# Key features without zero padding, and states summed with 64-column weights by image

## What was changed

The key features lose their zero half: 16 columns a head instead of 32, written by one add in place of four, and their preset to zero goes. The state sum takes each image by itself, with weights of 64 columns (four heads of 16): for each group of heads a 128-row product of the even tile, one of the odd tile, and two 64-row products of the middle tile, one for each image. So the rows of a state are ordered by image, then by head; the block mask `diag` is loaded to fit, in eight small transfers in the second step. In the token stage queries and keys keep zeros in the upper 16 of their 32 columns, preset once, and VectorE writes the features there directly; ScalarE writes only the queries a second time, separated by image in the order of the new state, TensorE transposes them into two other PSUM banks, ScalarE copies them, and the product with the state reads these. Five tiles share memory with others or become bf16.

```diff
-            (self.diag[:], t["diag"]),
...
+        self.diag_loads = [(self.diag[64 * half + 16 * j:64 * half + 16 * j + 16], t["diag"][32 * j:32 * j + 16])
+                           for half in range(2) for j in range(4)]
...
-        k_f = sb("k_features", [128, 2, PT, H, 2 * DH])
+        k_f = sb("k_features", [128, 2, PT, H, DH])
...
                 if n == 2:
+                    load(F.diag_loads, diag_loaded)
...
+                lower, upper = slice(0, 64), slice(64, 128)
+                of_images = ((slice(0, 128), 0, lower, True), (slice(0, 128), 2, upper, True),
+                             (lower, 1, lower, False), (upper, 1, upper, False))
                 for g in range(HG):
-                    for c in range(PT):
-                        last = pe.matmul(state_p[:, g * 4 * VE:(g + 1) * 4 * VE],
-                                         k_f[:, p, c, 4 * g:4 * g + 4, :].rearrange("p a b -> p (a b)"),
-                                         v_f[:, p, c, 4 * g:4 * g + 4, :].rearrange("p a b -> p (a b)"),
-                                         start=(c == 0), stop=(c == PT - 1))
+                    for tokens, c, image, first in of_images:
+                        last = pe.matmul(state_p[image, g * 4 * VE:(g + 1) * 4 * VE],
+                                         k_f[tokens, p, c, 4 * g:4 * g + 4, :].rearrange("p a b -> p (a b)"),
+                                         v_f[tokens, p, c, 4 * g:4 * g + 4, :].rearrange("p a b -> p (a b)"),
+                                         start=first, stop=not first)
...
-            nc.gpsimd.memset(k_f[:], 0.0).then_inc(preset, 1)
...
                     pool.wait_ge(exp_ready, m)
-                    lower, upper = slice(0, 64), slice(64, 128)
-                    for r, c, half in ((slice(0, 128), 0, 0), (slice(0, 128), 2, 1), (lower, 1, 0), (upper, 1, 1)):
-                        last = tt(k_f[r, p, c, :, half * DH:(half + 1) * DH], k_pos[r, c], k_e[r, c], ALU.add)
-                        if r != upper:
-                            steps_p.mark(last)
-                        if r == lower:
-                            steps_p.wait(pool)
-                    last.then_inc(kf_ready, 1)
+                    tt(k_f[:, p], k_pos[:], k_e[:], ALU.add).then_inc(kf_ready, 1)
...
+                    if m == 1:
+                        dve.wait_ge(diag_loaded, 16 * len(F.diag_loads))
                     tt(F.state[:, m - 1, :, 0:VE].rearrange("p (g a) b -> p g a b", g=HG),
                        state_p.rearrange("p (g a b) -> p g a b", g=HG, a=4),
                        F.diag[:].unsqueeze(1).broadcast_to([128, HG, 4, VE]), ALU.mult).then_inc(state_kept, 1)
...
-        qk_sq = sb("qk_sq", [FC, C, 2 * D])
...
+        qk_sq = qk_s[:].rearrange("p c h e -> p c (h e)")
         qk_x = sb("qk_x", [FC, C, 2 * H, DH])
-        qk_e = sb("qk_e", [FC, C, 2 * H, DH])
+        qk_e = qk_n
         qk_f = sb("qk_f", [FC, 2, C, 2 * H, 2 * DH])
+        qs_f = sb("q_by_image", [FC, C, HG, 2, 4 * DH])
...
+        qs_t = sb("q_t_by_image", [128, 2, C, HG, FC])
...
-        junk = sb("junk", [FC, 4, D])
+        junk = sb("junk", [FC, 4, D], BF16)
...
-        xf = sb("xf", [FC, C, D])
+        xf = o
...
+        qs_p = [bank[7], bank[2]]
...
+                    pe.wait_ge(qst_copied, tiles_to(n))
...
-                                         qk_t[:, p, c, 0, g, lo:hi], start=False, stop=True, skip_group_check=True)
+                                         qs_t[:, p, c, g, lo:hi], start=False, stop=True, skip_group_check=True)
...
+                    pe.wait_ge(preset, 2)
                     for c in range(tiles_of(n)):
-                        pe.wait_ge(halved_ready, (n - 1) * 2 + c + 1)
+                        pe.wait_ge(qkf_ready, (n - 1) * 2 + c + 1)
...
+                if s1:
+                    n, p = s1
+                    for c in range(tiles_of(n)):
+                        if c:
+                            pe.wait_ge(qkt_copied, (n - 1) * 4 + 1)
+                        pe.wait_ge(halved_ready, (n - 1) * 2 + c + 1)
+                        for g in range(HG):
+                            last = pe.transpose(qs_p[c][:, g * FC:(g + 1) * FC],
+                                                qs_f[:, c, g].rearrange("p a b -> p (a b)"), ident[:])
+                        last.then_inc(qst_done, 1)
...
-                            last = nc.scalar.activation(qk_f[:, p, c, :, half * DH:(half + 1) * DH], qk_e[:, c], ACT.Copy,
-                                                        scale=odd[:, c, half:half + 1])
+                            last = nc.scalar.activation(qs_f[:, c, :, half, :].rearrange("p g (j e) -> p g j e", e=DH),
+                                                        qk_f[:, p, c, 0:H, 0:DH].rearrange("p (g j) e -> p g j e", g=HG),
+                                                        ACT.Copy, scale=odd[:, c, half:half + 1])
                         last.then_inc(halved_ready, 1)
...
+                        act.wait_ge(qst_done, (n - 1) * 2 + c + 1)
+                        nc.scalar.copy(qs_t[:, p, c].rearrange("p g n -> p (g n)"),
+                                       qs_p[c][:, 0:HG * FC]).then_inc(qst_copied, 1)
...
-            pool.wait_ge(preset, 1)
+            nc.gpsimd.memset(qk_f[:, :, :, :, DH:], 0.0).then_inc(preset, 1)
+            pool.wait_ge(preset, 2)
...
-                        stt(qk_e[:, c], qk_e[:, c], 1.0, qk_x[:, c], ALU.min, ALU.max).then_inc(qkf_ready, 1)
+                        reuse(dve, qkt_done, 4 * n, 8)
+                        stt(qk_f[:, p, c, :, 0:DH], qk_e[:, c], 1.0, qk_x[:, c], ALU.min, ALU.max).then_inc(qkf_ready, 1)
```

More of the change, by code:

```diff
@@ L333, in phase_p @@
         late_constants = s("late_constants_loaded")
+        diag_loaded = s("diagonal_loaded")
         pixels_in = [s(f"pixels_loaded_{i}") for i in range(2)]
@@ L612, in _ @@
             nc.gpsimd.memset(quant.ones[:], 1.0).then_inc(preset, 1)
-            nc.gpsimd.memset(k_f[:], 0.0).then_inc(preset, 1)
             nc.gpsimd.memset(F.state[:, :, :, VE:].rearrange("p m h e -> p (m h) e"), 0.0).then_inc(preset, 1)
-            pool.wait_ge(preset, 9)
+            pool.wait_ge(preset, 8)
             G = [gate[:, i, :] for i in range(6)]
@@ L1043, in phase_a @@
         qkt_copied = s("qk_t_ready")
+        qst_done = s("q_transposed_by_image")
+        qst_copied = s("q_t_by_image_ready")
         st_done = s("scores_done")
@@ L1319, in body @@
                     reuse(act, vf_ready, n, 1)
+                    reuse(act, rope_ready, 2 * n, 2)
                     for c in range(tiles_of(n)):
@@ L1362, in body @@
                     n, p = s1
-                    reuse(act, qkt_done, 4 * n, 8)
                     for c in range(tiles_of(n)):
@@ L1620, in body @@
                     link(stt(r, half, 1.5, r, ALU.add, ALU.mult))
+                    reuse(dve, qkf_ready, 2 * n, 2)
                     for c in range(tiles_of(n)):
@@ L1642, in body @@
                     den_v.wait(dve)
+                    reuse(dve, xft_done, s2[0], 1)
                     for c in range(tiles_of(n)):
```

## The program it belongs to

```python
h = patches @ W + b                                   # 768 -> 192
latent = silu(rmsnorm(layernorm(h)) @ w_comp)         # 128
q, k, v = split(latent @ w_qkv)                       # 12 heads of 16
k_f = elu(rope(rmsnorm(k))) + 1
q_f = elu(rope(rmsnorm(q))) + 1
kv_states = cumsum(k_f * v * gate * dt / df) * df     # 16 x 16 of each head, over the tokens
z_states = cumsum(k_f * dt / df) * df
out = (q_f @ kv_states) / max(q_f . z_states, 1e-5)
h = h + ffn(x + out @ w_proj * silu(latent @ w_outgate))
```

## Where the time went without the edit

| what | before |
|---|---|
| time, median of three runs | 1036.2 us (1034.78 to 1036.84) |
| profiled execution, span of the slowest core | 1029.3 us |
| spans of the eight cores in it | 1014.2 to 1029.3 us |
| PE, DVE, ACT, POOL busy, share of the span | 82%, 71%, 50%, 50% |
| prefix stage | about 0 to 500 us |
| token stage | about 500 to 680 us |

### Its profile

How to read it: one execution, slowest core, us unless ns; L and a number is a source line. 1 busy time by engine, 2 the same in 40 slices (tenths; PEclk the granted TensorE clock), 3 DMA queues, 4 the chain that set the end, 5 groups by cost and what they waited for, 6 DMA issues and landing times. The chain is left out here.

```text
span 1029.3 us, 18428 instructions; the slowest of 8 cores (1014.2 to 1029.3 us)
## 1 busy us (share of the span) xinstructions
PE 844.2 (82%) x6091; PEld 702.9 (68%) x6091; DVE 732.3 (71%) x2338; ACT 511.7 (50%) x1231; POOL 511.1 (50%) x901
## 2 busy tenths in 40 slices
PE   3788999999999999987557999997881883999963
PEld 3676777777777777775545778775671883888852
DVE  2589999999999999997455555754423575677741
ACT  1556666666666666664023244334312770358652
POOL 3155666665566666655456445554304652024434
PEclk9889999999999999996677999997896996599975
DMA  6521222222122222210100010000006410111100
GB/s 185 153 93 47 93 93 93 93 93 88 65 80 92 94 93 93 94 60 1 62 25 7 1 40 24 1 9 9 8 13 160 107 54 27 25 33 26 30 20 20
DMA packets 31241, 61.81 MB, mean 60 GB/s; under 512 B 10353, under 2 KB 24522, under 8 KB 26954
## 3 DMA queue, kind: packets, MB, share of 16 engines
q1 hardware_dynamic: 31146, 60.64, 19.0%
HBM read 56.82 MB, written 3.80 MB: 59 GB/s over the span
## 5 line engine op out<-in xcount | busy, mean ns | idle before, releaser
L435 PE MATMUL banks<-p_w_tok_centred,p_pixels 128*128 128x192 f32 x1152 | 210.3, 334 | 21.9 <-DMA p_pixels<-pre_pixels 21.9
L435 PEld LDWEIGHTS banks<-p_w_tok_centred,p_pixels 128*128 128x128 f32 x1152 | 195.1, 194 | 41.0 <-issue 24.1
L457 PE MATMUL banks<-p_v_weighted,p_k_features 128*128 128x68 f32 x576 | 75.7, 289 | 32.9 <-POOL p_k_features L668 32.9
L457 PEld LDWEIGHTS banks<-p_v_weighted,p_k_features 128*128 128x128 f32 x576 | 71.2, 202 | 40.6 <-POOL p_k_features L668 40.6
L668 POOL TENSOR_TENSOR p_k_features<-p_k_positive_part,p_k_exp 64x192 f32<-64x192 f32 (+1 forms) x128 | 92.2, 740 | 2.5
L444 PE MATMUL banks<-p_w_latent_outputs,p_lat 128*128 128x432 f32 x192 | 77.4, 540 | 4.3 <-DVE p_lat L853 4.3
L643 POOL TENSOR_TENSOR p_k_rotated<-p_k_rotated,p_r_k 128x576 f32<-128x576 f32 x32 | 37.4, 1167 | 82.6 <-DVE p_r_k L922 82.6
L592 ACT ACTIVATE p_below<-p_below 128x1152 bf16<-128x1152 bf16 x62 | 71.9, 1166 | 0.0
L538 ACT ACTIVATE p_junk<-p_xc 128x192 f32<-128x192 f32 x96 | 34.8, 362 | 61.7 <-DVE p_xc L769 61.7
L778 DVE TENSOR_SCALAR p_below<-p_abs_w,p_trial_bits 128x1152 bf16<-128x1152 f32 x62 | 60.6, 978 | 1.1
L1121 PE MATMUL banks<-a_xf_t,f_w_gu 96*128 96x256 f32 (+1 forms) x224 | 53.6, 386 | 4.9 <-DVE a_scores L1528 4.2
(11 more groups left out here) (406 smaller groups left out, 2185.5 us busy)
## 6 DMA issues: line engine op xcount, KB each, us to landing
p_pixels<-pre_pixels SPq DMA_DIRECT2D x32, 1152.0 KB, 5.3
a_pixels<-pixels SPq DMA_DIRECT2D x6, 768.0 KB, 4.6
c_h_in<-h_after_b SPq DMA_DIRECT2D x26, 48.0 KB, 2.2
c_h_res<-h_after_b SPq DMA_DIRECT2D x26, 48.0 KB, 2.2
out<-c_h_new SPq DMA_DIRECT2D x26, 48.0 KB, 2.0
h_after_b<-b_h_new SPq DMA_DIRECT2D x13, 93.8 KB
p_abs_w<-q_w SPq DMA_DIRECT2D x2, 576.0 KB, 10.9
h_after_a<-a_h_new SPq DMA_DIRECT2D x6, 192.0 KB, 2.0
```

The lines of the kernel that those rows point to most:

```text
L435: last = pe.matmul(h_p(n, c), pixels[:, p, k, c * 128:(c + 1) * 128], w_c[:, k, :], start=(k == 0), stop=(k == PIX_T - 1))
L457: last = pe.matmul(state_p[:, g * 4 * VE:(g + 1) * 4 * VE], k_f[:, p, c, 4 * g:4 * g + 4, :].rearrange("p a b -> p (a b)"), v_f[:, p, c, 4 ...
```

## Expected

The prediction took VectorE, partly waiting for GpSimd, to limit the prefix stage, where the change mostly acts. Its sum: 1036.2 - 6 (scale chain) - 2 (last two steps) + 1 (token stage) = about 1029 us, range 1004 to 1038.

## Timing with the edit

The edit saved 2.5% of the run time.

The changed kernel takes 1009.6 us (median; 1007.2 to 1012.7) beside 1036.5 us before: a ratio of 0.9747 (95% interval 0.9722 to 0.9772). The prediction had the direction, and its range of 1004 to 1038 us holds the time, but it forecast a gain of 7 us and 27 were measured. A few executions, two of the four of the first experiment and two of the ten of the last among them, fell into a state in which the cores of one die show a lower granted clock than the others, and are left out of the comparisons.

A forecast was written before the change was run, and what follows sets the result against it.

The forecast's parts named there:

- 0.2 us earlier: Prefix stage: VectorE's scale chain behind the gate's product begins 0.2 us earlier a step, 0.2 x 31 = 6 us gained.
- The side case: Prefix stage: were VectorE not held by the long add, 1.1 us a step would come through, time near 1002 us.
- The last two steps: End of the prefix stage: two steps run without search and wait for the key features; about 2 us gained.
- The token stage: Earlier query and key transposes in seven steps against extra transposes and copies; +1 us altogether, with GpSimd's longer preset.
- The slower case: Comparison and gate's product both wait out longer adds, 0.2 us a step; token steps 1 us later; about 1045 us; slower 0.13.

The follow-up runs named there:

- the first experiment: The changed kernel with its single add kept, but the state sum back at 18 matmul records a step with 128-column weights; 1006.1 and 1011.4 us, midway 1008.7.
- the last: The kernel before, its prefix stage kept, with the token stage of the change; 1036.6 us beside 1036.1 before, ratio 1.000.

## Review

### Why the prediction missed the size

The main cause of the 27 us is that GpSimd writes the key features with one add of 1.41 us instead of four that took 2.87. It holds up VectorE, which sets the step of the prefix stage, for less time: the step fell from 13.72 to 12.91 us. With the single add and weights for the state sum that are 128 columns wide again, the step is 12.91 us; with the four adds and the new 64-column sum it is 13.71 us. So the add carries all of the step's gain, and the 64-column weights, though the sum itself fell from 2.23 to 1.68 us, none: TensorE then waits 0.51 us for VectorE instead.

- That VectorE limits the prefix stage, and that its instructions wait out GpSimd's adds, was right. A product of 36 columns took 1.42 us when an add of GpSimd began 0.03 us ahead of it, and 0.20 us when none ran. This agrees with the Trainium skill, page "SBUF — State Buffer", section "Who interferes with whom": a VectorE instruction with two SBUF inputs, or in a mode that uses both ports, and a GpSimd instruction that reads SBUF block each other whole, in the order of issue.
- That the second comparison of the quantile search (1152 columns) would lose by the longer add, and this 36-column product, one of the gate's, be free, was right too: 1.15 us became 1.96, and 1.42 became 0.20. These two give 0.41 us of the 0.81 a step; another 0.20 is a wait of VectorE for TensorE's embedding product, which the longer comparison now covers.
- **The step that failed is the sum of these, "0.2 us earlier" in each step.** That was forecast for the scale chain, VectorE's run of small 36-column instructions behind the gate's product. It starts 0.80 us earlier: counted from the bias add of the step's third tile, after 6.37 us in the kernel before and after 5.57 in the changed one. Three terms were too dear. The comparison was put at 1.35 us of wait and its full 0.82 us; it took 1.96, since an instruction that has waited needs less than its time alone once it is let in (the add had 1.34 us to run, which leaves 0.62). GpSimd's second add was to end 5.65 us after the bias add, behind the comparison; it ended at 5.34. And the forecast left about 0.5 us between that end and the scale chain; it took 0.23, as each of the small instructions starts 0.06 to 0.09 us before the one ahead of it ends. Over 30 steps the 0.6 us are 18 of the 20 us missed.
- The side case, 1.1 us a step if VectorE were not held by the long add, was too small as well: with an add over only half of the features, 0.79 us long, the step was 12.30 us, 1.42 under before, and the time 985.2 us. There TensorE was busy all of the time, so it is the next limit, or close to it.
- Left out of the sum: at the first state sums TensorE's clock had fallen to 1.2 GHz on five of the eight cores, on core 5 after waits of 0.83 and 0.81 us (granted 0.77 in 55 to 70 us), and with the single add it did not (1.00 on all). On core 5 the first three intervals between search counts fell from 49.3 to 43.5 us, 3.4 us more than three steps' gain; core 2 of the kernel before, whose clock had stayed at 1.00, needed 46.8. With the four adds and the narrow sum they are 46.7 to 48.9 us on the cores, much as before (46.8 to 49.6).
- The last two steps, put at 2 us, gave 2.6 us on core 5 (from the last search count to the token stage, 33.05 us became 30.41), and 1.1 to 3.4 on the cores.
- The token stage was put at +1 us. Changed alone, it costs nothing that can be measured (ratio 1.000, 0.998 to 1.002, which leaves room for 2 us either way), though its step grew from 35.3 to 35.9 us. Behind the shorter prefix its profiled execution is 4 us longer on the mean of the cores, and the last program part, whose code is unchanged, 3 us. The token stage's time goes with its clock: over the five profiled kernels with the new code it took 278 to 280 us on the twelve cores granted 0.90 over the stage, 286 to 288 us at 0.87, and 291 to 294 us on the six cores at 0.86 or less, where the kernel before took 282 to 283 us at 0.87. On core 4 of the changed kernel, with 291.3 us, the granted clock was 0.67 in 680 to 720 us, near the stage's end, where before it was 0.79 in 700 to 740. Why the clock falls for longer on some cores was not tried and stays open.
- The kernel with four adds and the narrow sum, whose steps are no shorter, came out 0.5% (5 us) under before. Its token stage, granted 0.90 on seven cores, is 3 us shorter in the profiled execution than before; the rest stays open.
- The slower case, put at 1045 us, does not add up: 0.2 us in 31 steps and 1 us in seven token steps, set on 1036, give 1049 us, or 1047 with the 2 us of the last steps taken off. It did not come about: the comparison does wait out the longer add (1.96 us), but the gate's product is released (0.20 us).

### What to carry to other kernels

Where VectorE is full, look in the timeline for a small instruction with a mean far above that of its like, and for a GpSimd instruction that begins just ahead of it: the time to win may be in GpSimd's instruction, even if GpSimd itself is half idle. Here merging four adds into one paid 0.81 us a step, and halving that one 0.61 more, but recount who waits for whom afterwards, with the starts overlapped as the trace has them and not end to end. And a wait that is as long as the gain proves nothing: TensorE's lost wait of 0.80 us was as long as the step's gain and had no part in it. Change each side alone.

### What the runs showed of the hardware

A blocked VectorE instruction doesn't start from nothing when GpSimd is done: the search's comparison needs 0.82 us alone, and 0.62 us after a wait behind the long add. Halving that add shortened it by just the 0.62 us that the add lost. GpSimd is held in its turn: its second add, begun 0.54 us before the comparison ended, took 1.81 us for 1.41.

The state sum took 124 ns a record with 128-column weights (2.23 us for 18) and 70 ns with 64 columns (1.67 us for 24), with 68 moving columns in both: its pace went with the weights' columns. The weight loads took 192 and 131 to 134 ns, and a 64-row load hardly less than a 128-row one. The Trainium skill, page "TensorE: Matmul & The Clock Gate", section "LDWEIGHTS (loading the stationary operand)", says that the columns count and not the rows; the trace agrees as to the rows, while the time of one record does not halve with the columns.
